# Two diagonal steps added on VectorE before the softmax sums, and a looser wait on stored expert outputs

**Trace summary.** One profiled execution on the slowest core, in us unless ns is written; L12 is line 12 of the kernel. 1 busy time (PEld: TensorE's weight loads), 2 busy tenths in 40 slices (PEclk: granted clock), 3 DMA queues, 4 the chain that ended last, 5 costly groups with the idle time before them and its releaser, 6 DMA issues.

```text
span 2202.9 us, 35613 instructions
## 1 busy us (share of the span) xinstructions
PE 2122.8 (96%) x11772; PEld 1464.6 (66%) x11772; DVE 1474.3 (67%) x2788; ACT 1207.1 (55%) x2149; POOL 1214.3 (55%) x519
## 2 busy tenths in 40 slices
PE   6999999998899999999999999999989999999999
PEld 5787777776445455555545455454458999999977
DVE  5333333335786777767776677776459999999954
ACT  4222222222255465655655566566669999999941
POOL 3122111112277798997988899899844444444410
PEclk9999999999799999999999999999999999999999
DMA  7322332341500202011030011001047644444477
GB/s 231 120 96 91 101 110 82 120 126 51 111 20 21 59 21 54 20 40 40 21 73 21 20 40 40 11 6 45 13 154 194 149 82 79 76 77 80 76 241 237
DMA packets 106582, 178.79 MB, mean 81 GB/s; under 512 B 22592, under 2 KB 32832, under 8 KB 106080
## 3 DMA queue, kind: packets, MB, share of 16 engines
q1 hardware_dynamic: 83408, 130.61, 20.4%
q0 software_dynamic: 18448, 38.24, 9.6%
q10 hardware_dynamic: 4608, 8.39, 1.0%
HBM read 104.95 MB, written 71.70 MB: 80 GB/s over the span
## 4 chain that ended last, share of the span: by engine, by line
PE 61%; DVE 6%; POOL 3%; DMA 2%; SPq 1%; issue 1%; ACT 1%; ACTq 0%; DVEq 0%; POOLq 0%
PE p_sc L1374 12%; PE p_o L1398 11%; PE p_prep L1350 10%; PE p_yr L1701 6%; PE p_ur L1690 6%; PE p_gr L1690 6%; PE p_a L1785 4%; DVE chunk_max L1264 2%; PE p_prep L1424 2%; POOL prob_sum L1185 2%; SPq L1131 1%; PE p_prep L1415 1%; DVE masked_scores L1267 1%; DVE masked_scores L1274 1%; DMA y_scratch<-ye,slot_token_and_weight 1%
## 5 line engine op out<-in xcount | busy, mean ns | idle before, releaser
L1185 POOL TENSOR_TENSOR prob_sum<-prob_sum,probs 128x2048 f32<-128x2048 f32 (+1 forms) x172 | 782.5, 4549 | 164.1 <-ACT probs L1231 125.1
L1231 ACT ACTIVATE probs<-p_sc 128x512 f32<-128x512 f32 x960 | 521.9, 601 | 354.2 <-PE p_sc L1374 240.5
L1264 DVE TENSOR_REDUCE chunk_max<-p_prep 128x1 f32<-128x1024 f32 x256 | 303.0, 1216 | 79.8 <-PE p_prep L1350 79.4
L1267 DVE CUSTOM_DVE_ANT_0 masked_scores<-p_prep,masked_tail 128x640 f32<-128x640 f32 (+3 forms) x256 | 252.5, 1019 | 89.4 <-PE p_prep L1350 89.3
L1550 POOL DMA_INDIRECT y_scratch<-ye,slot_token_and_weight x71 | 129.8, 1828 | 250.8 <-ACT ye L1625 250.8
L1398 PE MATMUL p_o<-probs,v_all 128*32 128x512 f32 (+3 forms) x2304 | 266.8, 535 | 0.1
L1635 DVE TENSOR_TENSOR gu_lr<-weights,gu_hr 128x704 fp32r<-128x704 f32 x284 | 240.6, 888 | 6.8 <-ACT gu_hr L1580 4.4
L1374 PE MATMUL p_sc<-q_rest,k_early 98*128 98x512 f32 x524 | 213.0, 439 | 4.1 <-DMA q_rest<-max_T 4.1
L373 POOL TENSOR_TENSOR hT_l<-hf,hT_h 128x512 fp32r<-128x512 f32 x40 | 51.9, 1296 | 296.7 <-ACT hT_h L434 296.7
L1580 ACT ACTIVATE gu_hr<-weights 128x704 fp32r x284 | 208.8, 787 | 8.3 <-PE p_ur L1690 5.7
L1350 PE MATMUL p_prep<-k_early,q_rest 96*128 96x512 f32 (+2 forms) x608 | 189.1, 398 | 19.0 <-DVE chunk_max L1264 12.0
(11 more groups left out here) (220 smaller groups left out, 4143.7 us busy)
## 6 DMA issues: line engine op xcount, KB each, us to landing
q_rest<-q_columns_scratch SPq DMA_DIRECT2D x84, 256.0 KB, 4.5
q_columns_scratch<-qT_h SPq DMA_DIRECT2D x32, 256.0 KB, 2.0
q_columns_scratch<-qT_l SPq DMA_DIRECT2D x32, 256.0 KB, 2.1
xr<-in_L_attn_x SPq DMA_DIRECT2D x32, 256.0 KB, 2.9
xn_scratch<-xn SPq DMA_DIRECT2D x8, 1024.0 KB, 5.4
y_scratch<-y_sb SPq DMA_DIRECT2D x32, 256.0 KB, 2.0
attention_scratch<-o_sb SPq DMA_DIRECT2D x32, 256.0 KB, 5.0
y_in<-y_scratch SPq DMA_DIRECT2D x32, 256.0 KB, 4.1
```

Of the source, the lines that this page charges most:

```text
L1185: pool.tensor_tensor(total, total, probs_of(g)[:, t0:HG], ALU.add).then_inc(added, 1)
L1231: act.activation(probs_of(g)[:, qt], p_sc[:, n % SC_BANKS], ACT.Exp, scale=SCALE).then_inc(exp_done, 1)
L1264: dve.tensor_reduce(chunk_max[:, b % 2, at:at + 1], bank, AX.X, ALU.max).then_inc(x_read, 1)
L1267: dve.tensor_tensor_reduce(out=masked_scores[:, n % 2, 0:cols], in0=bank[:, 0:cols], in1=mask[:, 2 * QB - cols:2 * QB], scale=1.0, scalar= ...
```

**Old kernel.**

| | us |
|---|---|
| median of 3 runs (lowest to highest) | 2209.08 (2208.24 to 2209.49) |
| the profiled execution, its own time | 2204.69 |
| its span | 2202.9 |
| TensorE matmul busy | 2122.8 (96%) |
| VectorE busy | 1474.3 (67%) |
| ScalarE busy | 1207.1 (55%) |
| GpSimd busy | 1214.3 (55%) |
| between 1,100 and 1,300 us (attention): TensorE, VectorE, ScalarE, GpSimd busy | 193.69, 142.89, 111.10, 169.73 of 200 |
| between 520 and 1,600 us: matmuls of the pieces (L1350) waiting for VectorE | 18.9 + 7.2 + 6.5 in 65 waits |
| between 1,620 and 2,040 us: ScalarE's copy of an expert's output waiting for an earlier store | 3.8 in 5 waits |

**Computes.**

```python
def layer(x):                                  # x: (2, 2048, 512)
    xn = layernorm(x)
    return x + attention(xn) + moe(xn)

def attention(xn):                             # 16 query heads, 2 key/value heads, 32 columns each
    scores = einsum('bqkgd,bskd->bkgqs', Q, K) / sqrt(32)
    scores = where(causal, -inf, scores)
    return einsum('bkgqs,bskd->bqkgd', softmax(scores), V) @ Wo + bo

def moe(xn):                                   # 8 experts, 2 per token, inner width 352; shared width 704
    g = silu(einsum('td,edh->teh', xn, w_gate)) * einsum('td,edh->teh', xn, w_up)
    routed = einsum('teh,ehd,te->td', g, w_down, top2_softmax_weights)
    return routed + silu(xn @ sw_gate) * (xn @ sw_up) @ sw_down
```

**Modification.** In each block the last diagonal steps are added by VectorE, in place, into the first of the diagonal steps that GpSimd leaves and that has fewer than 512 columns. In most blocks this is the step of 384 columns, which takes in those of 256 and 128. In the first block of queries of seven of the eight units GpSimd adds the step of 384 columns itself, so there the step of 256 columns takes in that of 128. Over the 32 blocks VectorE has 57 additions more, 25 of 4 x 256 and 32 of 4 x 128 elements a partition, and TensorE sums as many steps less. An addition stands at the head of the next step in VectorE's program, behind the weighing of the values; the last block's stands ahead of its sums. `summed_columns`, from which the pieces are spread, becomes smaller with it. In the experts ScalarE waits for the store two tiles back instead of one before it writes a buffer `ye`, of which there are two.

```diff
@@ -878,6 +878,7 @@
             x_made, x_read = sem("x_made"), sem("x_read")
             fin_step, max_done = sem("fin_step"), sem("max_done")
             sc_done, exp_done, pv_done, added = sem("sc_done"), sem("exp_done"), sem("pv_done"), sem("added")
+            folded = sem("folded")
             sums_read, inv_step = sem("sums_read"), sem("inv_step")
             o_out, inv_done, o_ready = sem("o_out"), sem("inv_done"), sem("o_ready")
             o_stored = [sem("o_stored0"), sem("o_stored1")]
@@ -962,6 +963,21 @@
                 if g in SLOT:
                     return probs[:, SLOT[g]]
                 return prob_sum[:, block_of(g) % 2]
+
+            def folded_into(b):
+
+                apart = [g for g in range(block_start(b) + 1, block_start(b + 1)) if g not in ADDED_BY]
+                return [g for g in apart if not full(g) and first_tile(g) >= 1][0]
+
+            def folds_of(b):
+
+                return list(range(folded_into(b) + 1, block_start(b + 1)))
+
+            FOLD_STEP, folds = {}, 0
+            for b in range(len(BLOCKS)):
+                for g in folds_of(b):
+                    folds += 1
+                    FOLD_STEP[g] = folds
 
             def adds_of(b):
 
@@ -997,7 +1013,8 @@
 
             def summed_apart(b):
 
-                return [g for g in range(block_start(b) + 1, block_start(b + 1)) if g not in ADDED_BY]
+                return [g for g in range(block_start(b) + 1, block_start(b + 1))
+                        if g not in ADDED_BY and g not in FOLD_STEP]
 
             def summed_columns(b):
 
@@ -1067,10 +1084,12 @@
                 cut = [len(mine) * j // 3 for j in range(4)]
                 gap = [[("piece", a) for a in mine[cut[j]:cut[j + 1]]] for j in range(3)]
                 next_ = [("scores", qt) for qt in query_tiles(g + 1)] if g + 1 < NG else []
-                out_ = gap[0] + next_[0:1] + gap[1] + next_[1:2] + gap[2] + next_[2:3] + [("weigh", g)]
+                ready = [("fold", d) for d in (g - 1,) if d in FOLD_STEP]
+                out_ = ready + gap[0] + next_[0:1] + gap[1] + next_[1:2] + gap[2] + next_[2:3] + [("weigh", g)]
                 if g > 1 and end_of_block(g - 1):
                     out_.append(("sums", block_of(g - 1)))
                 if g + 1 == NG:
+                    out_.append(("fold", g))
                     out_.append(("sums", block_of(g)))
                 out_ += next_[3:4]
                 return out_
@@ -1302,6 +1321,15 @@
                     dve.transpose(max_T[:, b % 2], max_aug[:, b % 2].rearrange("p a n -> p (a n)").bitcast(F32)
                                   ).then_inc(max_done, 1)
 
+                def fold(g):
+
+                    b = block_of(g)
+                    into, t0 = folded_into(b), first_tile(g)
+                    dve.wait_ge(pv_done, g + 1)
+                    wait(dve, folded, FOLD_STEP[g] - 1)
+                    whole = probs_of(into)[:, t0:HG]
+                    dve.tensor_tensor(whole, whole, probs_of(g)[:, t0:HG], ALU.add).then_inc(folded, 1)
+
                 def invert(b):
 
                     n = TURN[("sums", b)]
@@ -1323,6 +1351,8 @@
                     for what, a in layout(g):
                         if what == "piece":
                             piece(a)
+                        elif what == "fold":
+                            fold(a)
                         elif what == "sums":
                             if a == len(BLOCKS) - 1:
                                 xT_lo(dve, 0)
@@ -1416,6 +1446,7 @@
                                             start=total_first, stop=not total_first)
                         return ins
 
+                    pe.wait_ge(folded, FOLD_STEP[folds_of(b)[-1]])
                     if total_first:
                         total()
                     for g in apart:
@@ -1441,7 +1472,7 @@
                             scores(g + 1, a)
                         elif what == "weigh":
                             weigh(a)
-                        else:
+                        elif what == "sums":
                             if a == len(BLOCKS) - 1:
                                 transpose_x(pe, 0, 0)
                             sums(a)
@@ -1620,8 +1651,8 @@
                         upper(act, 0)
                     if before:
                         act.wait_ge(y_done, t)
-                        if not (isinstance(t, int) and t < 2):
-                            act.wait_ge(y_stored, 16 * (t - 1))
+                        if not (isinstance(t, int) and t < 3):
+                            act.wait_ge(y_stored, 16 * (t - 2))
                         act.activation(ye[:, 1 - k], p_y[:], ACT.Copy, scale=slot_weight[:, bass.ds(t - 1, 1)]
                                        ).then_inc(y_out, 1)
 
```

**Outcome.** Slower: a run takes 3.6% more time than it did.

| | before | after |
|---|---|---|
| median, us | 2209.28 | 2287.68 (2280.58 to 2298.95, 4 runs) |
| ratio to before, 95% interval | | 1.0364 (1.033 to 1.0397) |
| the profiled execution, its span | 2204.69, 2202.9 | 2285.32, 2283.6 |
| TensorE, VectorE busy | 2122.8, 1474.3 | 2156.2, 1585.9 |
| pieces' matmuls waiting for VectorE in attention | 32.6 in 65 waits | 79.8 in 48 waits |

The granted clock is given as a share of TensorE's full 2.4 GHz; its lower level, 1.2 GHz, is 0.50. The last two rows are read from the profiled executions.

A forecast was written before the change was run, and what follows sets the result against it. TensorE was taken to bound attention and the experts. Of at most 19 us saved in the sums, VectorE's delays left some 5 us, and the looser wait gave nothing: 2204.5 us, between 2192 and 2221.

The forecast's parts named there:

- What the sums save: Ends of blocks in attention, TensorE: both narrow steps save 0.7 us in 25 blocks, less in seven; 19 us at most.
- What VectorE's additions take: Ends of blocks in attention: 0.69 us for 512 elements, about 1.2 us for 1,024, 53 us over all.
- How a delay turns into time: Ends of blocks: the wide addition holds up TensorE's next piece but one by about 1.3 us, the narrow adds 0.1.
- What is left without the collision: Attention: about a third of blocks keep their 0.7 us and TensorE waits a little less elsewhere; some 5 us left.
- The block followed through: One block's end: 0.7 us lost, against 0.6 us from half a piece less in the last step; about level.
- The strongest way to the other side: Attention: the spread leaves the pieces where they are, and 21 blocks lose 0.7 us each, giving 2221 us.
- The looser wait: Experts, wait on stored outputs: frees at most 3.8 us of ScalarE, but TensorE bounds the experts, so no gain.

**Why the prediction was wrong.**

The forecast was 2204.5 us, from 19 us that the sums save and VectorE's work set against it. The measured time was 2287.68 us, and the ratio 1.0364 (1.033 to 1.0397).

**The main cause.** The wide addition of VectorE reads two operands in SBUF, and it stood still whenever an addition of GpSimd was running: in one block, at 1,050 us, it lasted 5.38 us, ending 1.1 us after GpSimd's, and 3.53 us on average over 25. At the end of a block TensorE has only two banks for the maxima, so it stopped with VectorE, for 4.12 us in that block, and after the stop its granted clock was at the lower level, 0.50, for 5.9 us. The whole loss lies in attention, which took 1132.0 instead of 1047.3 us; what follows it took 578.1 instead of 583.3 us. With a reduction of the same elements in the addition's place, which has one operand in SBUF, the kernel took 2191.41 us; with the addition kept and GpSimd's additions cut to one column of each 512, 2190.43 us; with three such reductions in a row in place of each wide addition, which hold VectorE for about as long as the addition did on average (3 x 1.21 against 3.53 us), 2291.17 us. These three kernels have the old wait in the experts. That the reduction writes less than the addition is not what makes the difference: VectorE's masking of scores, which reads one operand from SBUF and writes 1,024 elements a partition to it, took 1.22 us within GpSimd's additions as it did without them. What is left is the second operand in SBUF.

**What the sums save: right in the block looked at.** The prediction took 0.7 us a block for the two narrow steps, from three steps that took 1.41 us. The step of 384 columns alone takes 0.75 us after the change, which leaves 0.66 us.

**What VectorE's additions take: wrong, and this is the step that failed.** The prediction put 1.2 us on the wide one, and it measured 3.53 us on average. The 1.2 us came from subtractions of VectorE in the experts' stage. Those have both operands in SBUF too, but GpSimd makes no additions at that stage. In attention GpSimd was adding for most of the time, 169.73 us of 200 with all its work, and this row lay in the table of the profile before; the two were never set side by side. The rate itself was right: 1.226 and 0.674 us with GpSimd's additions cut, and 1.22 us in the changed kernel for the two wide additions that met none. The narrow addition stands close behind the wide one's delay: 22 of the 32 had no GpSimd addition beside them and took 0.65 to 0.69 us, the other ten took 0.73 to 3.94 us, and the average was 0.91 us.

The Trainium skill has this rule on its page "SBUF — State Buffer", in the section "SBUF: two separate sides": VectorE and GpSimd share a pair of ports, which a VectorE operation with two SBUF inputs and a GpSimd operation that reads SBUF take in turn, each for its whole instruction. The trace agrees: 5.38 us beside GpSimd's 4.56 us and 1.22 us without it. The section "Who interferes with whom" says that a VectorE instruction with at most one SBUF input, outside the modes that use two ports, stays clear of GpSimd; here the reduction took 1.22 us while an addition of 4.62 us was running.

**How a delay turns into time: the place was right, the size was not.** The prediction saw that VectorE works without gaps at the ends of blocks and that a delay there goes straight to TensorE; it reckoned 1.3 us for the wide addition, all at the full clock. That a stop also costs clock was not in the sum, and this is the second term that failed. In the block looked at, the stretch from the block's last weighing of values to the end of its sums took 12.07 us with the addition and 5.60 us with the reduction. Of the 6.47 us between them 4.12 us are the wait; the matmuls behind it took 1063.96 - 1057.11 = 6.85 us instead of 1027.97 - 1023.42 = 4.55 us, 2.3 us more. Over the kernel the addition cost 2287.68 - 2191.41 = 96 us more than the reduction; TensorE's waits for the maxima account for 79.8 - 29.7 = 50 us of them. The same 11,316 matmuls kept TensorE busy for 2156.2 instead of 2109.8 us, which is the other 46 us; the granted clock between 700 and 1,500 us was 0.92 instead of 0.99. So the lower clock accounts for these 46 us, though no run held the clock up by itself.

**What is left without the collision: too low.** The prediction kept 5 us of the 19. Without the collision VectorE's additions gained 13.5 us, with GpSimd's cut on both sides of the comparison, and the kernel with reductions was 17 us under the one before. The block followed through was forecast to come out level or 0.7 us worse. From the weighing of the step of 256 columns to the end of the sums the stretch shrank from 8.94 us before to 1027.97 - 1020.03 = 7.94 us with the reductions. Its sums are 0.65 us shorter there, and the smaller modelled sums took a whole piece out of the last step, two instead of three, and not half a one. The piece is then done in another step, so the 1.0 us of this stretch is no net gain.

**The strongest way to the other side** was named as pieces staying where they are, for 2221 us. In the block looked at they did not stay; the loss came from elsewhere and was over six times as large as that would have been.

**The looser wait: nothing was forecast.** In the kernel before, with the loop laid out anew for it, it measured a ratio of 0.9981 (0.9967 to 0.9994), at most a few us.

**What to carry to other kernels.**

Before work is moved to VectorE, look at what GpSimd does in that stretch: if both read two operands from SBUF, the rate of the same instruction in another stage says nothing, and what is left of GpSimd's instruction comes on top, here up to 4.2 of its 4.6 us. An instruction that lasts between 1.2 and 5.4 us for one shape is waiting inside its busy time; set the other engines' timelines beside the longest of them. A stop of TensorE must be priced twice, as the stop and as what it costs in clock: here a stop of 4.12 us was followed by 5.9 us at the lower clock, 2.3 us more. Before the change 65 waits of at most 1.2 us stood beside a granted clock of 0.99, after it 48 waits of up to 4.4 us beside 0.92.

**What the runs showed of the hardware.**

- VectorE's addition of two SBUF operands ended 1.1 us after GpSimd's addition in the block shown (1054.95 and 1056.05), which is nearly its whole time alone (1.22 us), and so did all 22 wide additions that met one. So hardly anything of the work was done while it stood.
- GpSimd's addition is held up by VectorE's as well: one that began at 1095.66, while VectorE's was at work to 1096.60, took 5.34 us instead of 4.6 us. In the changed kernel 15 of its 172 additions took over 5 us, in the kernel before none.
- VectorE's reduction of SBUF data was not touched by GpSimd: 1,215 ns on average over 25, of which 18 lay wholly within an addition of GpSimd.
- The clock fell after a single wait in a busy stretch: TensorE was busy for 8.00 of 8.00 us at 1.00, waited 4.12 us, and then ran 5.9 us at 0.50, the lower of its two levels (1.2 GHz), before it was back at full clock.
